# Embedding gather: 256 + 128 rows of table 0 by byte address from SP and ScalarE, 256 rows of table 22 by one-hot matmuls

**Profile.** The page is one execution under the profiler, slowest core; times in us unless marked ns, Lnnn a source line. Parts: engine busy times, 40 slices in busy tenths (PEclk is TensorE's granted clock), DMA queues, the critical chain, the costliest instruction groups (busy, mean ns, idle before and its releaser), DMA issues.

```text
span 260.4 us, 1689 instructions
## 1 busy us (share of the span) xinstructions
PE 94.9 (36%) x282; PEld 48.8 (19%) x282; DVE 24.6 (9%) x54; ACT 20.5 (8%) x42; POOL 97.5 (37%) x109
## 2 busy tenths in 40 slices
PE   2665042007005100600600577730087777810025
PEld 0241011003002000200200234310033333610024
DVE  3010010001001000000100122210022222400001
ACT  2000000000000000000000011100011111310002
POOL 4777777777777777777710000000000000000000
PEclk9999998555555755555575599996559999985557
DMA  7983423554334244242210000000000000000000
GB/s 191 298 179 59 56 51 49 54 54 47 59 51 54 52 56 46 55 54 57 51 20 0 1 1 2 4 1 2 1 1 2 1 1 3 5 1 1 2 21 20
DMA packets 9022, 10.83 MB, mean 42 GB/s; under 512 B 2906, under 2 KB 7379, under 8 KB 9011
## 3 DMA queue, kind: packets, MB, share of 16 engines
q0 software_dynamic: 3264, 6.69, 17.7%
q1 hardware_dynamic: 4624, 3.80, 4.9%
q10 hardware_dynamic: 1123, 0.23, 0.4%
HBM read 10.45 MB, written 0.26 MB: 41 GB/s over the span
## 4 chain that ended last, share of the span: by engine, by line
SPq 59%; issue 37%; PE 2%; DMA 0%; ACT 0%; DVE 0%
SPq L163 40%; SPq L162 13%; SPq L160 6%; SPq L151 1%; PE first_layer L273 1%; PE mlp L291 1%; DMA emb<-in_L_rec_tables 0%; PE final L299 0%; PE turn L264 0%; PE final L285 0%; SPq L148 0%; ACT y L435 0%; DVE h L377 0%
## 5 line engine op out<-in xcount | busy, mean ns | idle before, releaser
L181 POOL DMA_INDIRECT emb<-in_L_rec_tables,row_idx x101 | 95.5, 946 | 30.8 <-issue 30.8
L246 PE MATMUL first_layer<-emb_t,w 128*128 128x512 f32 x96 | 61.8, 777 | 115.3 <-issue 87.5
L246 PEld LDWEIGHTS first_layer<-emb_t,w 128*128 128x128 f32 x96 | 20.2, 234 | 137.8 <-issue 107.5
L367 DVE TENSOR_TENSOR emb_sum<-turn,emb_sum 128x512 f32<-128x512 f32 x23 | 15.9, 692 | 185.2 <-issue 104.4
L422 ACT COPY emb_t<-turn 128x512 f32<-128x512 f32 x24 | 14.1, 586 | 198.5 <-remote 113.7
L238 PE MATMUL turn<-ident,emb 128*128 128x128 f32 x96 | 17.8, 315 | 15.9 <-DMA emb<-in_L_rec_tables 15.9
L238 PEld LDWEIGHTS turn<-ident,emb 128*128 128x128 f32 x96 | 14.7, 168 | 33.1 <-issue 17.0
L264 PE MATMUL turn<-ident,emb 128*128 128x128 f32 x8 | 2.5, 316 | 22.8 <-DMA emb<-in_L_rec_tables 22.8
L273 PE MATMUL first_layer<-late_t,w 128*128 128x128 f32 x32 | 6.1, 319 | 1.1 <-ACT late_t L426 0.8
L264 PEld LDWEIGHTS turn<-ident,emb 128*128 128x128 f32 x8 | 1.3, 158 | 23.2 <-DMA emb<-in_L_rec_tables 23.0
L273 PEld LDWEIGHTS first_layer<-late_t,w 128*128 128x128 f32 x32 | 4.9, 219 | 2.5 <-ACT late_t L426 2.5
(11 more groups left out here) (36 smaller groups left out, 18.7 us busy)
## 6 DMA issues: line engine op xcount, KB each, us to landing
emb<-in_L_rec_tables SPq DMA_DIRECT2D x256, 0.5 KB
w<-in_L_rec_W SPq DMA_DIRECT2D x2, 1152.0 KB
emb<-in_L_rec_tables,row_idx POOLq DMA_INDIRECT x101
w<-in_L_rec_W SPq DMA_DIRECT2D x1, 768.0 KB
w<-in_L_rec_W SPq DMA_DIRECT2D x1, 256.0 KB
out<-y SPq DMA_DIRECT2D x4, 64.0 KB, 1.6
w<-in_L_rec_W ACTq DMA_DIRECT2D x1, 128.0 KB
cat_sb<-in_r_cat_features ACTq DMA_DIRECT2D x1, 52.0 KB
```

The source lines that it names most:

```text
L181: nc.gpsimd.indirect_dma_start(emb[:, t, c, :], None, rows, bass.IndirectOffsetOnAxis(ap=index, axis=0)).then_inc(landed, 16)
L246: mm = nc.tensor.matmul(first_layer[k][:, :], w1[:, t, chunk(k)], emb_t[:, t % SLOTS, :], start=False, stop=False, skip_group_check=True)
L367: nc.vector.tensor_tensor(emb_sum[:, :], turn[t % 2][:, :], emb_sum[:, :], ALU.add).then_inc(added, 1)
```

**Timings so far.**

| what | before |
|---|---|
| time, median of 3 runs (lowest, highest) | 262.67 us (262.66, 263.09) |
| the profiled execution: its own time, its span | 262.23 us, 260.4 us |
| mean granted TensorE clock | 0.729 |
| busy: PE, PE weight load, DVE, ACT, POOL | 94.9, 48.8, 24.6, 20.5, 97.5 us |
| moved by DMA | 10.83 MB |
| share of the chain that ended last: SP's sequencer, issue, PE | 59%, 37%, 2% |

**Reference program.**

```python
# B, T, V, D = 512, 26, 6250, 128; 13 numerical features; hidden sizes 256, 128, 1
emb = jax.vmap(lambda tab, idx: tab[idx])(tables, cat_features)      # [T, B, D]; indices out of range are clamped
emb_btd = jnp.transpose(emb, (1, 0, 2))
linear_output = jnp.sum(emb_btd, axis=1) + relu(numerical @ w_wide + b_wide)
x = jnp.concatenate([numerical, emb_btd.reshape(B, T * D)], axis=1)
x = relu(x @ W1 + b1)
x = relu(x @ W2 + b2)
return sigmoid(x @ W3 + b3 + linear_output)                          # [B, D]
```

**Patch.** SP fetches (0, 2) and (0, 3), ScalarE (0, 1), eight rows after each table's copy; both take the row's address in bytes from a register. Table 0 moves from the first turn to turn 20 of 0 to 23 (its tile (0, 0) is still gathered first). The last two chunks of table 22 are no longer gathered: the whole table is loaded in 13 DMAs, all but the first two of which SP issues between its rows, and 49 one-hot matmuls, spread over turns 2 to 21, pick the rows, already transposed. GpSimd gathers 99 tiles and is held to five tiles, not two tables, ahead of what has landed.

```diff
-AHEAD = 2
-BY_SYNC = [(14, 3), (24, 3)]
+AHEAD = 5
+BY_SYNC = [(0, 2), (0, 3)]
+BY_SCALAR = [(0, 1)]
+ROWS_A_STEP = 8
+PICK_TABLE, PICK_FROM, PICK_RING, PICK_STEPS, PICK_PIECE, ROWS_A_PIECE = 22, 2, 6, (2, 22), 4, 20
...
+    ORDER = [*range(1, BODY - 3), 0, *range(BODY - 3, BODY)]
+    def blocks(step):       # 49 blocks of 128 rows over turns 2 to 21
+        lo, hi = PICK_STEPS
+        return range((step - lo) * BLOCKS // (hi - lo), (step + 1 - lo) * BLOCKS // (hi - lo)) if lo <= step < hi else range(0)
+    row_bytes = tables.bitcast(U8).rearrange("t v d -> t (v d)")
...
+        def load_piece(eng, i):                  # 4 blocks, 256 KB
+            lo, hi = i * PICK_PIECE, (i + 1) * PICK_PIECE
+            eng.dma_start(block_rows[:, lo:hi, :],
+                          tables[PICK_TABLE, 0:PER * P, :].rearrange("(p j) d -> p j d", j=PER)[:, lo:hi, :]
+                          ).then_inc(blocks_loaded[i], 16)
+        def load_places(eng, t, c, lo):
+            regs = [eng.alloc_register(f"at{c}_{lo + i}") for i in range(REGS)]
+            eng.load(regs, cat_byte[t * CH + c:t * CH + c + 1, lo:lo + REGS])
+            return regs
+        def fetch_row(eng, reg, t, c, b):
+            at = eng.snap(reg, donate=True, min_val=0, max_val=(V - 1) * ROW)
+            eng.dma_start(emb[b:b + 1, t, c, :].bitcast(U8), row_bytes[t:t + 1, bass.ds(at, ROW)]
+                          ).then_inc(fetched[t, c], 16)
...
-                        row = sp.snap(reg, min_val=0, max_val=V - 1)
-                        sp.dma_start(emb[lo + i:lo + i + 1, t, c, :], tables[t, bass.ds(row, 1), :]
-                                     ).then_inc(fetched[t, c], 16)
+            for n, (t, c, lo) in enumerate(batches):
+                regs = load_places(sp, t, c, lo)
+                for i in range(REGS):
+                    fetch_row(sp, regs[i], t, c, lo + i)
+                    done = n * REGS + i + 1
+                    if done % ROWS_A_PIECE == 0 and done // ROWS_A_PIECE + 1 < PIECES:
+                        load_piece(sp, done // ROWS_A_PIECE + 1)
...
+            def pick_block(j):                   # TensorE
+                if j % PICK_PIECE == 0:
+                    pe.wait_ge(blocks_loaded[j // PICK_PIECE], 16)
+                pe.wait_ge(hot_ready, j + 1)
+                n = P if j < PER else REST
+                mm = nc.tensor.matmul(pick_bank[:, 0:PW], block_rows[0:n, j, :], hot[0:n, j % PICK_RING, :],
+                                      start=(j == 0), stop=(j == PER))
+                mm.then_inc(hot_used, 1)
...
-            for t in range(BODY):
-                turn_table(t)
-                sum_table(t)
+            for step in range(BODY):
+                turn_table(step)
+                for j in blocks(step):
+                    pick_block(j)
+                sum_table(step)
+                if step == BODY - 2:
+                    sum_picked()
...
-            nc.vector.tensor_copy(cat_int[:, :], cat_row[:, :]).then_inc(ints_ready, 1)
+            nc.vector.tensor_scalar(cat_byte[:, :], cat_row[:, :], float(ROW), None, ALU.mult).then_inc(bytes_ready, 1)
...
+            def hot_block(j):                    # VectorE
+                if j >= PICK_RING:
+                    dve.wait_ge(hot_used, j - PICK_RING + 1)
+                nc.vector.tensor_scalar(hot[:, j % PICK_RING, :], pick_row[:, :], row_no[:, j:j + 1], None, ALU.is_equal
+                                        ).then_inc(hot_ready, 1)
...
+                for t, c, b in places[step * ROWS_A_STEP:(step + 1) * ROWS_A_STEP]:   # ScalarE, after the copy of a turn
+                    if b % REGS == 0:
+                        regs = load_places(act, t, c, b)
+                    fetch_row(act, regs.pop(0), t, c, b)
```

More of the change, by code:

```diff
@@ L7 @@
 I32 = mybir.dt.int32
+U8 = mybir.dt.uint8
 ALU = mybir.AluOpType
@@ L13 @@
 SLOTS = 4
-AHEAD = 2
-BY_SYNC = [(14, 3), (24, 3)]
+AHEAD = 5
+BY_SYNC = [(0, 2), (0, 3)]
+BY_SCALAR = [(0, 1)]
 REGS = 32
+ROWS_A_STEP = 8
+PICK_TABLE = 22
+PICK_FROM = 2
+PICK_RING = 6
+PICK_STEPS = (2, 22)
+PICK_PIECE = 4
+ROWS_A_PIECE = 20
 W1_CUTS = [0, 2, 8, 17, 26]
@@ L28, in build, with elsewhere, by_pool, width @@
     TILES = LATE * CH
-    WHOLE = 16 * CH
-    assert B == CH * P and D == P and H2 == P and KH == 2 and T * CH <= P and W1_CUTS[-1] == T
+    PER = V // P
+    REST = V - PER * P
+    BLOCKS = PER + 1
+    ROW = D * 4
+    PW = (CH - PICK_FROM) * P
+    PC = PICK_FROM * P
+    PIECES = PER // PICK_PIECE + 1
+    assert 0 < REST <= P and PER % PICK_PIECE == 0
+    assert B == CH * P and D == P and H2 == P and KH == 2 and T * CH <= P and W1_CUTS[-1] == T
+    ORDER = [*range(1, BODY - 3), 0, *range(BODY - 3, BODY)]
+    assert len(ORDER) == BODY and all(t == 0 for t, c in BY_SYNC + BY_SCALAR)
+    def elsewhere(t, c):
+        return (t, c) in BY_SYNC + BY_SCALAR or (t == PICK_TABLE and c >= PICK_FROM)
+    BODY_TILES = [(0, 0)] + [(t, c) for t in ORDER for c in range(CH) if (t, c) != (0, 0) and not elsewhere(t, c)]
+    def by_pool(t):
+        return sum(not elsewhere(t, c) for c in range(CH))
+    def width(t):
+        return PC if t == PICK_TABLE else B
+    def blocks(step):
+        lo, hi = PICK_STEPS
+        return range((step - lo) * BLOCKS // (hi - lo), (step + 1 - lo) * BLOCKS // (hi - lo)) if lo <= step < hi else range(0)
     rows = tables.rearrange("t v d -> (t v) d")
+    row_bytes = tables.bitcast(U8).rearrange("t v d -> t (v d)")
     ctx = ExitStack()
@@ L56, in build @@
         cat_row = sb("cat_row", [T * CH, P])
-        cat_int = sb("cat_int", [T * CH, P], I32)
+        cat_byte = sb("cat_byte", [T * CH, P], I32)
         base = sb("base", [P, T, CH], I32)
@@ L83, in build @@
         y = sb("y", [P, CH, D])
+        block_rows = sb("block_rows", [P, BLOCKS, D])
+        pick_cat = sb("pick_cat", [P, PW], I32)
+        pick_lim = sb("pick_lim", [P, PW])
+        pick_neg = sb("pick_neg", [P, PW])
+        pick_row = sb("pick_row", [P, PW])
+        row_int = sb("row_int", [P, BLOCKS], I32)
+        row_no = sb("row_no", [P, BLOCKS])
+        hot = sb("hot", [P, PICK_RING, PW])
+        pick_t = sb("pick_t", [P, PW])
         first_layer = [bank(f"first_layer{k}") for k in range(KH)]
@@ L90, in build @@
         wide_bank, vec_bank = final
+        pick_bank = mlp[1]
         first_loaded = sem("first_loaded")
@@ L107, in build @@
         rows_ready = sem("rows_ready")
-        ints_ready = sem("ints_ready")
-        fetched = {tile: sem(f"fetched{tile[0]}_{tile[1]}") for tile in BY_SYNC}
+        bytes_ready = sem("bytes_ready")
+        fetched = {tile: sem(f"fetched{tile[0]}_{tile[1]}") for tile in BY_SYNC + BY_SCALAR}
+        pick_cat_loaded = sem("pick_cat_loaded")
+        blocks_loaded = [sem(f"blocks_loaded{i}") for i in range(PIECES)]
+        row_int_ready = sem("row_int_ready")
+        row_no_ready = sem("row_no_ready")
+        pick_steps = sem("pick_steps")
+        hot_ready = sem("hot_ready")
+        hot_used = sem("hot_used")
+        pick_copied = sem("pick_copied")
+        pick_added = sem("pick_added")
         num_turned = sem("num_turned")
@@ L115, in build @@
         wide_ready = sem("wide_ready")
-        gathered = [sem(f"gathered{t}") for t in range(BODY)]
+        gathered = {t: sem(f"gathered{t}") for t in ORDER}
         turned = sem("turned")
@@ L138, in build @@
         SMALL = 7
-        def by_pool(t):
-            return sum((t, c) not in fetched for c in range(CH))
+        def load_piece(eng, i):
+            lo, hi = i * PICK_PIECE, (i + 1) * PICK_PIECE
+            if hi <= PER:
+                eng.dma_start(block_rows[:, lo:hi, :],
+                              tables[PICK_TABLE, 0:PER * P, :].rearrange("(p j) d -> p j d", j=PER)[:, lo:hi, :]
+                              ).then_inc(blocks_loaded[i], 16)
+            else:
+                eng.dma_start(block_rows[0:REST, PER, :], tables[PICK_TABLE, PER * P:V, :]).then_inc(blocks_loaded[i], 16)
+        def load_places(eng, t, c, lo):
[6 more added lines that the diff above has]
+                          ).then_inc(fetched[t, c], 16)
         block = ctx.enter_context(nc.Block())
@@ L152, in _ @@
                              ).then_inc(loaded, 16)
[L155 to L161, removed]
-                        row = sp.snap(reg, min_val=0, max_val=V - 1)
-                        sp.dma_start(emb[lo + i:lo + i + 1, t, c, :], tables[t, bass.ds(row, 1), :]
-                                     ).then_inc(fetched[t, c], 16)
+                if i == 0:
+                    sp.dma_start(pick_cat[:, :], cat[PICK_TABLE, PC:B].partition_broadcast(P)).then_inc(pick_cat_loaded, 16)
+                if i == 1:
+                    load_piece(sp, 0)
+                    load_piece(sp, 1)
+            sp.wait_ge(bytes_ready, 1)
+            batches = [(t, c, lo) for t, c in BY_SYNC for lo in range(0, P, REGS)]
+            for n, (t, c, lo) in enumerate(batches):
[5 more added lines that the diff above has]
```

(115 more changed lines are left out.)

**Predicted.** SP's row fetches bound the kernel before, TensorE the changed one: five tables by 143 us, seventeen more in 61, two in 6, ending at 210; late tiles and end 17, ScalarE's index loads 1: 228 us, range 204 to 255.

**Outcome.** Change in run time: -4.7%.

The changed kernel takes 251.16 us (median; 249.39 to 256.59) against 262.86 us before (262.53 to 263.58): a ratio of 0.9534, 95% interval 0.9508 to 0.9561. The ratio and its interval leave out the slow execution of 256.59 us, which is over 1.5% above the fastest of this kernel; the others took at most 251.94 us. The profiled execution took 252.05 us with a span of 250.3 us; the span runs from its first instruction to its last.

A forecast was written before the change was run, and what follows sets the result against it.

The forecast's parts named there:

- What bounds the kernel before: SP's 256 rows, fetched one by one, set the end; the last late tile waits for them, last rows at 251 us.
- The slow stretch and its price: While GpSimd gathers, each instruction of SP or TensorE takes about 1.4 us; with three fewer gathers this ends near 143 us.
- one instruction a row: SP's row fetch keeps only the DMA: about 93 rows by 143 us, others at 0.25 us, table 0 in by 195.
- The forecast's own alternative: Slower case for SP's row fetches: two instructions a row instead of one, about 255 us in all; no separate chance given.
- TensorE becomes the limit: After SP's rows: TensorE finishes five tables by 143 us, then seventeen at 3.6 us, meeting table 0 near 200 us.

**Why the prediction was right about the direction and three times too large.**

**The main cause.** The kernel got 11.7 us faster because SP, the engine that fetches 256 rows of table 0 one by one and on whose last row the end waits, needs two instructions for each row instead of three (a MOVE and the DMA; the register operation for the multiplication is gone). While GpSimd gathers, until about 144 us (the slow stretch), each SP instruction takes about 1.4 us, so a row costs 2.9 us there instead of 4.2, and 0.32 us instead of 0.42 afterwards (the quick stretch). With the old row form put back (a row number, multiplied for each DMA) and all else changed, SP issued its last row at 247.7 us instead of 219.7 and the kernel took 280.5 us, in one execution: the row form is worth 29.4 us. The rest of the change costs 17.5 us, above all because the last row is now needed earlier in the order: 29.4 us of work stand behind it, where 8.4 us stood before.

**What bounds the kernel before: right.** SP's rows set the end, as the forecast said of the kernel before; they still do in the kernel after. SP's sequencer holds 59% and 58% of the chain that ended last.

**The slow stretch and its price: right.** The forecast took 1.4 us an instruction while GpSimd gathers, and an end of that stretch near 143 us. It ended at 143.8, and two and three instructions a row measured 2.9 and 4.2 us. With 48 of the gathers replaced by plain DMAs it ended at 78.2 us and the kernel took 194.8 us. For TensorE, whose spacing of 22.4 us for 16 instructions gave the forecast its 1.4 us, the price holds only as a mean. Between ScalarE's copies at 57.7, 91.3 and 129.8 us lie 33.6 and 38.5 us; in program order 24 and 28 instructions stand between the transposes that these copies wait for (16 of a table, and 4 for each of two and three blocks of the pick, the one-hot matmuls that select 256 rows of table 22), which at 1.4 us makes 33.6 and 39.2. But the trace has TensorE's instructions in bursts: those of 91.9 us are done in 5 us, and the next copy comes 33 us later. What holds that copy back is not shown.

**The failed step: "one instruction a row".** The forecast took it that both the multiplication and a copy of the register go, and that only the DMA is left of a row. The trace of the kernel after shows 256 MOVEs (the register copy) beside 256 DMAs. So 67 rows were issued in the slow stretch, not 93, and a later row cost 0.32 us, not 0.25: table 0 was in at 221 us, not at 195. The trace before showed that MOVE on L163, the line of the DMA itself, and the register operation on L162, the line of the snap; only the second is what the change took away:

```profile
L162 SPq FUSED_REGOPS  x256: 2/53/1398, 7.4 to 250.7; - x128
L163 SPq MOVE emb<-in_L_rec_tables x256: 2/29/1398, 7.5 to 250.7; - x128
```

The forecast's own alternative, two instructions, about 255 us, is what happened. A smaller part of SP's lateness, 4.8 us, is a term that the forecast left at nothing: the 13 loads of table 22 that SP issues before and between its rows. Without them, and with two more gathers, the last row was in at 216.1 us instead of 220.9.

**"TensorE becomes the limit": wrong as a result.** The forecast had TensorE reach table 0 near 200 us, after SP, with 28 us to go. It reached it at 198 us, partly by luck: the transposes of six tables (turns) were copied by 143 us and those of a seventh at 143.9, where the forecast had five, and the 13 turns after that took 3.9 us each on average, not 3.6. Nine took 3.1 to 3.5 us, but four took 5.1 to 6.1 us: the first, two in which ScalarE loaded addresses for 2.1 us, and one in which TensorE waited 2.8 us for a piece of table 22. The two misses about cancel. TensorE then stood 22.6 us for SP, with 29.4 us to go. Without that wait I estimate 198 + 29.4 = 227 us, near the 228 of the forecast: the miss of the total is SP's lateness.

**What the forecast did not say.** It counted the turns behind table 0, but held SP to be done before TensorE gets there, and so did not ask whether a later place would be better. With table 0 as the last of the 24 turns, and nothing else changed, the kernel took 241.5 us, 9.7 less, with SP's last row in only 1.1 us earlier. Nor did it ask whether the pick pays: without it the kernel took 247.5 us, about 1% less. SP's first row then went out at 7.2 us instead of 11.1, and it had 17 rows by 15 us instead of 3; that and the loads between the rows cost more than the 2.7 us by which two gathers fewer shorten the slow stretch. And byte addresses alone, in the old kernel with SP on tables 14 and 24, gave only 256.5 us against 263.6: there an ALU_OP, most likely the addition of the table's offset, takes the place of the multiplication, and a row keeps three instructions. So the third one fell away only with the move to table 0; that it is the zero offset that does it is argued, not shown.

**From the notes.** The Trainium skill, "DMA: Bandwidth & Descriptors", section "Issuing engines are not separate DMA queues", says that issuing DMAs from several engines only saves the sequencer's time to initiate one, which is usually small relative to the DMA. For a single row in the quick stretch this trace agrees: the row takes SP 0.32 us, and the last one lands 1.2 us after its DMA's start. Beside gathers it does not: a row takes SP 2.9 us there. And the 256 issues follow one another on SP, so that their sum sets the end.

**Left open.** Why SP's instructions, and TensorE's turns, are held up beside gathers was not shown. Nor was a kernel with one instruction a row tried.

**What to carry to other kernels.**

Where one sequencer issues hundreds of small DMAs with addresses from registers, count the instructions of each from the trace, register operations and moves included, and forecast from that count: here a simpler address expression gained 7.1 us where the count stayed at three, and 29.4 us where an instruction went. Then ask what stands behind the last of those DMAs in program order; making the slow stream shorter and also needing it earlier gives much of the gain back. Look at the small-DMA stream beside any engine that gathers: the same instructions can cost several times as much there.

**What the runs showed of the hardware that I had not expected.**

- While GpSimd's indirect gathers are served, SP's instructions come at about 1.4 us each, even register moves that otherwise take 0.03 us. Not every engine is held so: three compares of VectorE at 58.9 us in the kernel after, in the middle of that stretch, took 1.10 us together.
- With 48 gathers fewer that stretch ended 65.6 us sooner (78.2 against 143.8), 1.37 us a gather, though GpSimd issues one every 1.25 us; it outlasts the last gather's record by 5 us with 50 gathers and by 14 us with 98.
- A row DMA with its address in a register carries a MOVE of its own, and on tables 14 and 24 an ALU_OP as well: 0.32 us against 0.39 us a row when no gathers are served.
